# Attention after a convolution: where VectorE's four pieces of additions stand in the next image's step

### What does this kernel compute?

```python
def _L1_conv_ref(x, gq, gk, gv, Wq, Wk, Wv, mem_kv, Wo, bo, Wr):
    row_ft = x.mean(axis=3)
    col_ft = x.mean(axis=2)
    row_attn = _axial_attn(row_ft, col_ft, x.transpose(0, 1, 3, 2), N, Wq, Wk, Wv, mem_kv, Wo, bo, gq, gk, gv)
    col_attn = _axial_attn(col_ft, row_ft, x, M, Wq, Wk, Wv, mem_kv, Wo, bo, gq, gk, gv)
    Wr1, Wr2 = (Wr[:, :C], Wr[:, C:])
    out = jnp.einsum('dc,bcn->bdn', Wr1, row_attn)[:, :, :, None] + jnp.einsum('dc,bcm->bdm', Wr2, col_attn)[:, :, None, :]
    return out
...
x = x + _L0_conv_ref(_gn(x), ...)      # x: (64, 192, 56, 56)
x = x + _L1_conv_ref(_gn(x), ...)
```

### What was edited?

VectorE's order within a step is changed, and nothing else. Before, a step ended with pieces 0 and 1 of its image, the next step did piece 2 behind the squares and piece 3 behind the subtraction of the maxima. After it, a step ends with piece 0; the next step does piece 1 behind the squares, piece 2 behind the subtraction, and piece 3 behind the normalised softmax, ahead of the next features (`weigh`) and the first half of the next weights (`turn`). The last image still does all four at its end.

```diff
                     if late:
-                        add(late_slot, 2, i - 1)
+                        add(late_slot, 1, i - 1)
                     if attend:
                         wait(dve, "fn_sqrt", i + 1)
...
                         nc.vector.tensor_tensor(E[:], scores, over(zs[:, 0, :]), ALU.subtract).then_inc(S["s_sub"], 1)
                     if late:
-                        add(late_slot, 3, i - 1)
+                        add(late_slot, 2, i - 1)
...
                         nc.vector.tensor_tensor(E[:], E[:], over(zs[:, 4, :]), ALU.mult).then_inc(S["e_norm"], 1)
+                    if late:
+                        add(late_slot, 3, i - 1)
                     if weigh:
...
                         wait(dve, "term_mm", i + 1)
-                        for p in range(4 if last else 2):
+                        for p in range(4 if last else 1):
                             add(slot, p, i)
```

### What does the profiler show before the change?

The page is one execution under the profiler, slowest core; times in us unless marked ns, Lnnn a source line. Parts: engine busy times, 40 slices in busy tenths (PEclk is TensorE's granted clock), DMA queues, the critical chain, the costliest instruction groups (busy, mean ns, idle before and its releaser), DMA issues. The chain is left out here.

```text
span 5893.9 us, 129292 instructions
## 1 busy us (share of the span) xinstructions
PE 4964.9 (84%) x46030; PEld 3804.1 (65%) x46030; DVE 4651.2 (79%) x6465; ACT 3878.5 (66%) x11442; POOL 2481.6 (42%) x1776
## 2 busy tenths in 40 slices
PE   4899989999888999999999999587878787878786
PEld 2566666666556666666666666577777777777775
DVE  3688788788778788788788788677787878777777
ACT  2677777777677777777777777465656565656553
POOL 2333333333333333333333333565555555555652
PEclk7999999999999999999999999788888888888887
DMA  4688778878778888778778885766666666666663
GB/s 132 113 153 153 144 146 150 148 146 152 143 143 152 147 150 151 147 144 154 145 146 150 147 154 100 139 146 151 143 148 149 147 150 147 149 148 148 142 151 106
DMA packets 1278144, 851.00 MB, mean 144 GB/s; under 512 B 1207839, under 2 KB 1208729, under 8 KB 1276848
## 3 DMA queue, kind: packets, MB, share of 16 engines
q1 hardware_dynamic: 1277456, 841.77, 71.9%
HBM read 517.98 MB, written 320.95 MB: 142 GB/s over the span
## 5 line engine op out<-in xcount | busy, mean ns | idle before, releaser
L588 ACT ACTIVATE c_xhat<-c_pa 64x252 f32<-64x252 f32 (+1 forms) x3456 | 1388.5, 402 | 580.4 <-PE c_pa L490 550.9
L467 POOL TENSOR_TENSOR c_toep<-c_toep,c_minus 56x2352 f32<-56x2352 f32 x192 | 790.5, 4117 | 2280.8 <-DMA c_toep<-khat 2280.8
L520 PE MATMUL c_pd<-c_prodT,c_inv 128*112 128x448 f32 x3072 | 1388.1, 575 | 131.4 <-DVE c_prodT L707 131.4
L490 PE MATMUL c_pa<-c_fwd,s_x 114*64 114x168 f32 x12288 | 1126.3, 315 | 28.6 <-DMA s_x<-c_below 25.8
L603 ACT ACTIVATE c_prod<-c_pb,c_scale_of 128x224 f32<-128x224 f32 (+1 forms) x2304 | 891.8, 448 | 390.9 <-PE c_pb L507 377.0
L507 PEld LDWEIGHTS c_pb<-c_toep,c_xhat 120*64 120x64 f32 x16128 | 859.0, 138 | 412.8 <-issue 399.4
L507 PE MATMUL c_pb<-c_toep,c_xhat 120*64 120x112 f32 x16128 | 1006.6, 264 | 139.0 <-ACT c_xhat L588 100.0
L1047 PE MATMUL t_psum<-t_weights,t_xT 112*96 112x140 f32 x7168 | 1094.6, 300 | 1.6 <-ACT t_vfeat L1175 0.9
L490 PEld LDWEIGHTS c_pa<-c_fwd,s_x 114*64 114x64 f32 x12288 | 826.7, 139 | 303.1 <-issue 273.5
L1047 PEld LDWEIGHTS t_psum<-t_weights,t_xT 112*96 112x96 f32 x7168 | 949.3, 176 | 7.5 <-issue 1.3
L520 PEld LDWEIGHTS c_pd<-c_prodT,c_inv 128*112 128x112 f32 x3072 | 494.0, 181 | 609.3 <-issue 554.0
(11 more groups left out here) (138 smaller groups left out, 5203.3 us busy)
## 6 DMA issues: line engine op xcount, KB each, us to landing
c_toep<-khat SPq DMA_DIRECT2D x192, 882.0 KB
s_x<-in_x SPq DMA_DIRECT2D x192, 784.0 KB, 5.9
x<-s_x SPq DMA_DIRECT2D x192, 784.0 KB, 11.1
t_x<-x SPq DMA_DIRECT2D x128, 672.0 KB, 5.5
out<-t_x SPq DMA_DIRECT2D x128, 672.0 KB, 4.0
t_x<-x SPq DMA_DIRECT2D x128, 504.0 KB, 4.5
out<-t_x SPq DMA_DIRECT2D x128, 504.0 KB, 4.9
c_toep<-khat SPq DMA_DIRECT2D x192, 147.0 KB
```

The source lines that it names most:

```text
L467: nc.gpsimd.tensor_tensor(lower[:, :, :, 0], upper[:, :, :, 1], minus[0:W].rearrange("p (u v) -> p u v", u=1).broadcast_to([W, U, W]), ALU ...
L490: mm = pe.matmul(pa[HALF * j:HALF * j + HALF, k % 2, 4 * U * r:4 * U * r + 4 * U], x[0:KX, s, c, b0:b0 + HALF], fwd[:], start=True, stop=True)
L520: mm = pe.matmul(pd[0:KP, k % 2, 0:VP // 2 * HB], inv[:, 2 * vh + r, :], prodT[:, VP // 2 * part:VP // 2 * part + VP // 2, vh + r, :], sta ...
L588: ins = nc.scalar.activation(dst, src, ACT.Copy)
```

### What were the times without the change?

| | |
|---|---|
| median of 3 runs | 5882.56 us (5878.9 to 5889.47) |
| profiled execution | 5895.68 us, span 5893.9 us |
| TensorE matmul busy | 4964.9 us (84%) |
| VectorE busy | 4651.2 us (79%) |
| ScalarE busy | 3878.5 us (66%) |
| GpSimd busy | 2481.6 us (42%) |
| mean granted clock of TensorE | 0.922 |

### What did the forecast say?

In attention TensorE is the long engine but waits for VectorE's squares in three steps of four. 4.09 - 0.2 = 3.9 us in each of 49 steps takes 190 us off 5882.6: 5690 us, 5645 to 5745 in 8 of 10 cases.

### What happened to the run time?

Faster: a run takes 4.5% less time than it did.

The changed kernel takes 5615.44 us (median of 4, 5606.08 to 5627.6) against 5883.51 us (5878.9 to 5889.47): ratio 0.9545, 95% interval 0.9524 to 0.9566, so 268 us off. The profiled execution took 5627.6 us, span 5625.8 us; the mean granted clock of TensorE rose from 0.922 to 0.952.

A forecast was written before the change was run, and what follows sets the result against it.

The forecast's parts named there:

- The mis-sized term: Matmuls just behind TensorE's long wait: a shorter wait could give a little more there; no size given, capped by a busy VectorE.
- slow matmuls: TensorE's matmuls just behind the long wait for the squares, called slow because the clock is not full there; no size given.
- The wait term: TensorE's wait for the squares in attention: squares 4.09 us earlier, wait down from 5.8 to about 1.7 us.
- the cap that the prediction expected from VectorE: VectorE, then busy almost throughout, limits any extra gain from faster matmuls behind the shorter wait; no size given.
- Piece 1 ahead of the norms of Q and K: Between squares and norms, large replaces small piece: norms 0.9 us later, unnoticed, as VectorE idles 3.1 us for the scores.
- Piece 3 behind the softmax: Small piece ahead of next features and weights: 3.15 us fit VectorE's 2.96 us idle for the terms but for 0.2 us.
- The steps at the loop's edge: Nine of 39 steps lose about 5 us to TensorE's own issue stall and wait for no features; no gain counted.
- The way to slower: Late reload starves normalisation, displaced weights hold TensorE: 3.15 + 0.9 + about 2 us lost against 4.09, about 5980 us; slower: 0.03.

### Why the prediction had the direction right and the size wrong

**Main cause of the gain.** TensorE waited 5.8 us for VectorE's squares in three steps of four, because VectorE added two large pieces of 4.09 us first. With one of them moved behind the squares the wait fell to 0.9 us, and TensorE, which had run part of its next work at the lower clock after the long idle time, kept the full clock. The kernel went from 5883.51 to 5615.44 us. Each of the 49 steps off the loop's edge (the border of two passes of four images) became 5.8 us shorter: 3.1 us of TensorE's idle time and 2.7 us of its busy time went, with the same instructions.

**The mis-sized term: the clock.** The forecast was 190 us (3.9 us in each of 49 steps, 5690 us in all, at least 5645): the shorter wait alone, with the clock as "a little more" that a busy VectorE would cap. The steps were 49, but each lost 5.8 us. From norm matmuls to score matmuls TensorE was busy for 8.12 us at a mean granted clock of 0.65 before, and for 5.45 us at 1.00 after: 2.7 us a step that the sum left out. With matmuls of constants filling the wait and VectorE's order untouched, the kernel before took 5723.69 us, 160 us less, of which 148 us lie off the loop's edge, where the filler stands: the clock alone is worth more than half of the gain, if taken first. The trace of the kernel before had the rows for it, the "slow matmuls" that the prediction named and did not price.

The Trainium skill, in "TensorE: Matmul & The Clock Gate", Part 1: The HAM clock gate, says: "the default state is throttled, and activity releases the throttle." By that rule, matmuls that fill the wait should leave the clock up. The trace agrees: with the filler the stretch behind the wait ran at 1.00.

**The wait term was off too, the other way.** The forecast was 3.9 us a step from the shorter wait; TensorE's idle time fell by 3.1 us, so without the clock the gain would have come out smaller than forecast. The wait for the squares fell by 4.9 us, 0.8 more than the large piece lasts: from its first addition to the end of the squares VectorE took 11.4 us before and 6.8 us after, by means of the 49 steps, and why that is more than the piece was not tested. About 1.3 us came back as a new wait of TensorE for K, 36.6 us over 29 steps, and most of the rest as short waits for the copy of the softmax (0.2 us more) and for GpSimd (0.4 us). So the cap that the prediction expected from VectorE is there, on the idle time and not on the clock. VectorE idled 3.1 us for the scores and 2.96 us for the terms in each step before; after, these have 30.7 / 38 = 0.8 and 10.6 / 38 = 0.3 us left.

**Piece 1 ahead of the norms of Q and K.** The forecast was that the 0.9 us by which a large piece exceeds a small one would go unnoticed, as VectorE idled 3.1 us behind it. That missed: TensorE now waits 1.3 us for K. The rows fit that: before, in the step whose norm matmuls start at 4512.07 us, VectorE had K at 4517.53 us, 2.7 us ahead of TensorE's score matmuls at 4520.19 us; with K 0.9 us later and TensorE, at the full clock, 2.7 us sooner, TensorE is there about 1 us too early.

**Piece 3 behind the softmax.** The forecast was that 3.15 us fit into the 2.96 us of idle time for the terms but for 0.2 us. With that move alone the kernel took 5903.2 us, 0.3 us a step more, so it was sized nearly right, though in that run VectorE idled 3.2 us where the piece had stood. It is a cost by itself and needed all the same: with the large piece moved and both small pieces ahead of the softmax, TensorE waited 3.05 us for it and the kernel took 5837.95 us, 46 us less than before and not 268.

**The steps at the loop's edge.** They were forecast to gain nothing, because TensorE loses about 5 us there to its own stall and does not wait for the squares. They gained nothing and became 1.5 us longer, 31.99 us before and 33.45 us after, some 20 us in all: the stall itself grew from 46.2 / 9 = 5.1 to 59.0 / 9 = 6.6 us. What makes it longer stays open.

**The way to slower.** A slower kernel, about 5980 us, was held possible if the displaced weights held TensorE and the late reload of the last piece starved the normalisation. GpSimd does now wait for loads, 235.9 us in 38 steps, where it had waited for VectorE, but TensorE's own waits for GpSimd come to 10.4 us in those steps.

### What carries over to other kernels?

Price a wait of TensorE together with the work behind it: compare the granted clock and the length of the same instructions after the wait with those elsewhere in the step. Here 5.8 us of waiting cost another 2.7 us. To find the share of the clock without touching the cause of the wait, fill it with matmuls that nobody reads. When work that nobody waits for at once, like VectorE's pieces here, is spread over a step, look for a place for each piece right behind an instruction that the main engine waits for; two small pieces in one place, ahead of the softmax, cost back 222 of 268 us.

### What did the runs show that was not expected?

A wait of about 3 us, for the softmax in the kernel with both small pieces ahead of it, was also followed by slow matmuls: the transposes of the softmax (line 1100) took 415 ns each there, between 4500 and 5500 us, and 272 ns in the kernels before and after.

```profile
L1100 PE MATMUL t_chain<-t_eye,t_E 128*68 128x128 f32 x120 | 31.3, 415 | 0.0
```

And the kernel before runs 160 us faster with 22 more matmuls of 128 columns in three steps of four. Of this, 15 us lie in the intervals with the loop's edge, where no filler stands; the stall at the edge is shorter in that run (10.0 us in 3 waits between 4500 and 5500 us, before 35.3 us in 7). What shortens it stays open.
